# One group fewer through all experts in a routed mixture of experts

### What does this kernel compute?

```python
h = jnp.einsum('bti,bio->bto', x, W[cat_ids]) + b[cat_ids][:, None, :]
logits = jnp.einsum('btd,ed->bte', h, gate_w)
top_val, top_idx = jax.lax.top_k(logits, 2)
top_w = jax.nn.softmax(top_val, axis=-1)
y_all = jnp.einsum('btd,edm->btem', h, We)
y = jnp.sum(jnp.take_along_axis(y_all, top_idx[..., None], axis=2) * top_w[..., None], axis=2)
out = x + y
```

### What does the change do?

Only the first group is dense; the sixth is sparse. Its eight banks are spread over steps 2 to 9, and no bank stands in steps 10 to 12, behind the last step, or around the slot table. Two more tiles are sparse, so there are 57 slots and not 55. In the last step the gates of the last group are issued ahead of the ranks of the fifteenth. The store of the second dense group is gone.

```diff
-DENSE = (0, 5)
-DENSE_AT = {2: 1, 3: 1, 4: 1, 5: 1, 6: 1, 7: 1, 8: 1, 9: 1, 10: 1, 11: 1, 12: 1}
-
-LATE = 2
+DENSE = (0,)
+DENSE_AT = {2: 1, 3: 1, 4: 1, 5: 1, 6: 1, 7: 1, 8: 1, 9: 1}
...
                 load_slot(s)
-                if s == LOADS:
-                    store_dense(1)
...
-            for n in range(summed_banks, DENSE_BANKS):
-                add_bank(n)
             slot_low(0)
...
-                if g - 1 in SPARSE:
+                if g - 1 in SPARSE and g < GROUPS - 1:
                     ranks(g - 1)
                 if 0 <= g:
                     gates(g)
+                if g - 1 in SPARSE and g == GROUPS - 1:
+                    ranks(g - 1)
                 if g + 1 < GROUPS:
                     back(g + 1)
                 for _ in range(DENSE_AT.get(g, 0)):
                     dense(done)
                     done += 1
-            dense(done)
-            done += 1
             ranks(GROUPS - 1)
...
-            for n in range(done, DENSE_BANKS - LATE):
-                dense(n)
             flat = ps_turn[:].rearrange("p g k d -> p (g k d)")
...
-            for n in range(DENSE_BANKS - LATE, DENSE_BANKS):
-                dense(n)
             slot_turn(0)
```

More of the change, by code:

```diff
@@ L62, in build @@
     WE_STEP = E // len(WE_AT)
+    assert sum(DENSE_AT.values()) == DENSE_BANKS
     assert K * P == D and BT * T == P and TILES == G * GROUPS and K == 2 and GROUPS - 1 in SPARSE
```

### What did one profiled run look like?

How to read it: one execution, slowest core, us unless ns; L and a number is a source line. 1 busy time by engine, 2 the same in 40 slices (tenths; PEclk the granted TensorE clock), 3 DMA queues, 4 the chain that set the end, 5 groups by cost and what they waited for, 6 DMA issues and landing times.

```text
span 228.5 us, 6066 instructions
## 1 busy us (share of the span) xinstructions
PE 194.6 (85%) x1553; PEld 166.0 (73%) x1553; DVE 151.9 (66%) x680; ACT 60.1 (26%) x133; POOL 95.7 (42%) x170
## 2 busy tenths in 40 slices
PE   2634397999999999999696899999999999999920
PEld 1312165777777777777474799999999999999920
DVE  1301039966868777776886588888888888888830
ACT  3113038435333333333100122222222222222100
POOL 7200001354414444444740045656565656565650
PEclk9999998899999999999857999999999999999995
DMA  5999998789997899994344958777777776761000
GB/s 168 263 377 380 380 365 303 236 312 333 320 324 258 312 300 331 304 373 159 119 163 131 297 183 231 234 203 235 230 221 231 221 219 206 227 163 33 5 0 0
DMA packets 31234, 53.43 MB, mean 234 GB/s; under 512 B 4719, under 2 KB 11485, under 8 KB 31202
## 3 DMA queue, kind: packets, MB, share of 16 engines
q1 hardware_dynamic: 20018, 33.97, 48.2%
q0 software_dynamic: 4880, 11.09, 12.8%
q10 hardware_dynamic: 6304, 7.99, 10.7%
HBM read 37.73 MB, written 18.83 MB: 247 GB/s over the span
## 4 chain that ended last, share of the span: by engine, by line
PE 75%; DMA 9%; SPq 4%; DVE 4%; issue 3%; POOL 1%; POOLq 1%; ACT 0%
PE ps_exp L882 31%; PE ps_cond L801 12%; PE ps_exp L857 11%; PE ps_gate L821 6%; DMA w_sb<-W_dram 6%; PE ps_turn L784 3%; PE ps_back L812 3%; DMA rows<-x_dram 2%; PE ps_cond L794 2%; SPq L280 2%; PE ps_cond L866 2%; PE ps_back L866 2%; PE ps_turn L866 2%; POOL out_dram L429 1%; SPq L285 1%
## 5 line engine op out<-in xcount | busy, mean ns | idle before, releaser
L429 POOL DMA_INDIRECT out_dram<-acc,index x55 | 54.1, 983 | 49.2 <-DVE index L745 47.0
L882 PE MATMUL ps_exp<-we_hi,s_hi 128*128 x220 | 66.2, 301 | 1.0 <-DVE s_lo L736 1.0
L882 PE MATMUL ps_exp<-we_hi,s_lo 128*128 x220 | 61.5, 280 | 0.0
L882 PE MATMUL ps_exp<-we_lo,s_hi 128*128 x220 | 61.5, 279 | 0.0
L801 PE MATMUL ps_cond<-w_sb,x_turn 128*64 128x256 f32 x256 | 37.0, 420 | 10.8 <-DMA w_sb<-W_dram 10.8
L411 POOL DMA_INDIRECT rows_dram<-rows,place x28 | 27.6, 985 | 37.4 <-DVE place L600 33.2
L882 PEld LDWEIGHTS ps_exp<-we_hi,s_hi 128*128 128x128 f32 x220 | 41.5, 189 | 1.3 <-issue 1.2
L882 PEld LDWEIGHTS ps_exp<-we_lo,s_hi 128*128 128x128 f32 x220 | 41.6, 189 | 0.0
L882 PEld LDWEIGHTS ps_exp<-we_hi,s_lo 128*128 128x128 f32 x220 | 41.4, 188 | 0.0
L759 DVE SCALAR_TENSOR_TENSOR acc<-ps_exp,slot_rows 128x256 f32<-128x256 f32 x55 | 26.6, 483 | 13.6 <-PE ps_exp L882 13.6
L801 PEld LDWEIGHTS ps_cond<-w_sb,x_turn 128*64 128x64 f32 x256 | 18.6, 151 | 20.0 <-DMA w_sb<-W_dram 12.1
(11 more groups left out here) (139 smaller groups left out, 292.0 us busy)
## 6 DMA issues: line engine op xcount, KB each, us to landing
w_sb<-W_dram SPq DMA_DIRECT2D x64, 256.0 KB, 5.0
slot_rows<-rows_dram SPq DMA_DIRECT2D x55, 258.0 KB, 3.2
rows<-x_dram ACTq DMA_DIRECT2D x16, 256.0 KB, 5.6
rows_dram<-zeros ACTq DMA_DIRECT2D x1, 3612.0 KB, 20.9
we_f<-We_dram SPq DMA_DIRECT2D x8, 256.0 KB, 12.2
out_dram<-acc,index POOLq DMA_INDIRECT x55
out_dram<-acc_d SPq DMA_DIRECT2D x4, 128.0 KB
rows_dram<-rows,place POOLq DMA_INDIRECT x28, 5.8
```

What stands on the lines that cost most here:

```text
L429: pool.indirect_dma_start(out_rows, bass.IndirectOffsetOnAxis(ap=index[:, s % OUTS:s % OUTS + 1], axis=0), acc[:, s % OUTS, 1, :], None, b ...
L882: last = nc.tensor.matmul(ps_exp[n % BANKS][:, half * D:(half + 1) * D], h[:, j, k], w[:, k, bass.ds(c, D)], start=first, stop=(k == K - 1 ...
```

### What were the times without the change?

| | |
|---|---|
| median of 3 runs | 228.79 us (228.17 to 231.25) |
| the profiled execution | 230.27 us, its span 228.5 us |
| TensorE busy | 194.6 us (85%) |
| VectorE busy | 151.9 us (66%) |
| DMA share, 90 to 100 us | 0.95, at 307 GB/s, TensorE busy 10.00 of 10 us |
| DMA share, 140 to 160 us | 0.74, TensorE busy 20.00 of 20 us |
| granted clock, 90 to 110 us | 1.00 |
| granted clock, 110 to 118 us | 0.69 |
| granted clock, 118 to 130 us | 0.78 |
| dense banks ahead of the table's matmuls | 115.29 us, for 5.13 us |
| dense banks ahead of the first slot | 123.41 us, for 4.59 us |

### What happened to the run time?

Run time went up by 1.0%.

The changed kernel is about 1% slower: the ratio of its time to that of the kernel before is 1.0105 (95% interval 1.007 to 1.014). On the 229.58 us median of before (26 runs) that is 232.0 us, 2.4 us more; 1.7 us less were forecast. The plain median of the changed kernel is 233.77 us (230.0 to 240.47, 26 runs); it is higher because 17 of its 26 executions lay more than 1.5% above the fastest one (3 of 26 for the kernel before), and the ratio leaves such executions out. The profiled execution took 231.69 us with a span of 230.0 us, against 230.27 and 228.5 us before.

What follows compares the result with a forecast made beforehand. It took TensorE and nearly DMA to bound conditioning, then a serial table stretch, then TensorE-set slots. 3.3 + 1.6 - 2.7 - 0.3 - 0.7 - 2.9 = -1.7 us gave 227.1; predicted 227.0 us, 224.2 to 229.2 in 8 of 10 cases.

Steps and rivals of the forecast that it cites:

- Steps 10 to 12: Conditioning of the groups: three banks of 1.41 us removed, 2.7 us gained of 4.2, bounds 1 to 4.2.
- Around the table: Last turn of x to first slot: 0.3 us from gates, 0.7 from table matmuls, 2.9 before the first slot.
- given back by the clock: First slots: TensorE idle over 10 us without banks, so they start at half clock, costing about 1.6 us.
- the gates issued ahead of the ranks: Last step: exchanged gates give 0.3 us, since VectorE places the fifteenth group first.
- table matmuls that stand behind no banks: Slot table: its matmuls, inputs ready at 119.6 us but started at 120.42, gain 0.7 us.
- From the table to the first slot: Issue, landing, turn and split of the load: 5.4 us instead of 8.3 without banks, 2.9 us less.
- The slots: Slot loop, set by TensorE: two more slots at 1.63 us each add 3.3 us, fully on the path.
- strongest case for the other side: DMA holds weights back (0 to 0.5 us gained), half clock lasts twice as long: about 230.5 us.

### Why was the prediction wrong?

The forecast was 1.7 us less; 2.4 us more were measured. The main cause is that the eight banks taken away had been standing, for the most part, in time that TensorE has to wait anyway, while the slots put in their place stand on TensorE's path with nothing beside them: taking three banks out of steps 10 to 12 gave about nothing, and the slots grew by 4.4 us.

**Steps 10 to 12: forecast 2.7 us less, got 0.5 in these steps and 0.1 over the whole stretch.** This is the term that failed. The forecast's argument was that the weights land at 103.8 us and TensorE needs them at 106.65 us, so 2.7 us of the three banks' 4.2 can be gained. That looked at the weights only, and put the wait for x at nothing. x (256 KB a group) is loaded through ScalarE's queue, and its load is issued only about one step ahead of its use. The profile of the kernel before had the price, in its list of DMA issues:

```profile
rows<-x_dram ACTq DMA_DIRECT2D x16, 256.0 KB, 5.6
```

Between 70 and 100 us these loads took 6.1 us to land, and a step with a bank in it takes 5.6 us. From the issue of the last load to its use there were 6.8 us, with two banks of 1.41 us in between; without the two, 4.0 us are left (an estimate from these figures), less than any of these five loads took (5.4 to 6.4 us). In the changed kernel they took 6.3 us, and TensorE stood idle 2.9 us in all for x between 45 and 102 us, where before its matmuls never did. From the thirteenth to the sixteenth turn of x, which the three steps set, it took 16.23 us (82.63 to 98.86) against 16.76; from the sixth to the sixteenth 55.76 against 55.88.

Two runs show it from both sides. With three banks' work put back in these steps the kernel took 232.9 us, a ratio of 1.0127 (1.0054 to 1.0201), where 4.2 us more would have made 1.029; TensorE was idle for 0.2 us of the stretch. With half of the weights of the last six groups not loaded, and all multiplications kept, x landed after 4.6 us and the kernel took 228.9 us, 0.9948 (0.9868 to 1.0027). The Trainium skill, "Trainium Kernel Development and Optimization", Key Constraints, says that transfers issued from the SP, ACT and POOL queues all run on the same 16 DMA engines and interleave. The trace agrees: fewer bytes in SyncE's weights brought ScalarE's loads of x from 6.3 to 4.6 us. No run issued x earlier. The DMA share of the changed kernel was 0.98 between 45 and 100 us (0.91 before; the sixth group's 0.5 MB of scattered rows came on top) and 1.00 from 82.63 to 98.86 us, so I estimate that an earlier issue alone would give about 1 us of the 55.76; that is not shown.

One reading of the trace before was also too round: SyncE's issues were said to wait nowhere for TensorE, but between 60 and 100 us they did three times, for 2.1 us. It decided nothing here, since the weights were in time.

**Around the table: forecast 3.9 us less and 1.6 us given back by the clock, got about 2.8 and 1.9.** The shape was right. From the last turn of x to the table it became 0.5 us shorter; 1.0 was forecast, 0.3 for the gates issued ahead of the ranks, which no run tried alone, and 0.7 for table matmuls that stand behind no banks. With nothing to do, TensorE was at the half clock (granted 0.50 from 108.5 to 124.5 us), and the table's own matmuls took 1.50 us (117.05 to 118.55) against 0.93 before. From the table to the first slot it became 2.3 us shorter (2.9 forecast), since that slot waits until the third slot's rows have landed. The first two slots lasted from 124.51 to 129.70 us, 5.2 us, where two at the full clock take 3.3: 1.9 us. Multiplications that nothing reads, put where TensorE waits here, brought the table's matmuls back to 0.94 us in both kernels that had them, and gave no time: 1.0136 (1.0045 to 1.0227) in the changed kernel, and, in the changed kernel with three banks' work in steps 10 to 12 and the dense arrays at their old size, 1.0100 with them against 1.0099 without. They stood ahead of the first turns or the last ranks, which came later for it, so what the half clock costs the kernel as a whole is not shown by a time; the 1.9 us are from the rows.

**The slots: forecast 3.3 us, got 4.4.** The two slots cost what was said. But the pitch, the time from one slot to the next, rose from 1.622 to 1.644 us, and that on all of them: 1.1 to 1.2 us that the forecast didn't have. It comes from addresses: the dense groups' arrays had shrunk by 8.2 KB a partition and all that is allocated behind them had moved. With these arrays at their old size, and no instruction different, the pitch was 1.620 us, and again in two more kernels with the same placement.

**The end: 0.4 us more** behind the last slot's products; not followed up.

Without the first 43 us, where the two executions differ by 2.1 us ahead of any step that lost a bank, the stages sum to -0.1 - 0.5 - 2.3 + 6.2 + 0.4 = +3.7 us in the two profiles, and the ratio says +2.4 (1.6 to 3.2). The 6.2 us hold the 4.4 of the slots and the 1.9 of the clock. The difference between 3.7 and 2.4 is not explained; one profiled execution of each kernel can't settle it.

A cost that neither the forecast nor this profile has: in three other profiled kernels without work in steps 10 to 12 (one with multiplications only around the table, one with the dense arrays at their old size, one with half of the late weights) a wait of 1.0 to 1.7 us for x was followed by a fall to the half clock in the middle of the groups, and the `cond` matmuls of two tiles took 3.4 to 3.7 us and not 2.1. None of the three kernels with the banks' work in place shows it. So taking the banks out can cost 1.3 to 1.6 us there, in some executions.

The forecast's strongest case for the other side had DMA hold the weights back and the half clock last twice as long, and made 230.5 us of them; by its own terms the sum is 230.9 to 231.4 us. It was right that DMA eats the gain, but named the weights where it was x; the clock cost 1.9 us and not 3.2; and it lacked the slots' pitch. The measured 232.0 us lie outside the forecast's range, which ended at 229.2 us.

What stays open is how much a table stretch at the full clock throughout would be worth, how much an earlier load of x would, and how much of the 1.4 us of the old places reaches the total: the kernel with them alone took 232.6 us, 1.0107 (1.0031 to 1.0183).

### What carries over to other kernels?

Before work is moved from a stage that overlaps with DMA to one that doesn't, ask what the work cost where it stood: a stage in which TensorE is never idle and DMA is over 0.9 busy has two limits close together, and taking from one only uncovers the other. Look at every stream that the stage loads, not only at the largest, and compare the time from its issue to its landing with the time from its issue to its use, as that will be after the change. Work in a wait that TensorE has anyway is nearly free (0.5 us for 4.2 us here), as long as nothing that others wait for stands behind it; extra iterations of a loop that TensorE sets are paid in full. And if arrays change their size, compare the pitch of the inner loop before and after: it may move by a per cent with no instruction changed.

### What did the runs show of the hardware?

- The rate of a loop of matmuls hung on where its buffers lay in SBUF. With an 8.2 KB shift per partition the 12 products of a slot (start of the first to start of the last) took about 1.38 to 1.39 us in every place of the ring of ten load buffers; without it 1.35 to 1.38 us, and the same four places of the ten were the quick ones each time. The products themselves read the split operands, which had moved too, and the experts' matrices, which hadn't; they don't read the load buffers. The Trainium skill, "SBUF — State Buffer", Who interferes with whom, has the port pair shared by VectorE and GpSimd as the only point of contention. By that rule TensorE's products would wait for nobody; if what the addresses change is contention, the measurement decides, 1.644 against 1.620 us a slot. Whether it is contention, and with what, was not tried.
- The clock fell after TensorE's waits, and work ahead of a wait didn't keep it up. With multiplications up to about 122 us and then a wait until 126.1 us for a slot's rows, the granted clock still fell, from 127.3 to 130.7 us, while the slots' products were already running. In the groups' steps it fell after waits of 1.0 to 1.7 us for x in three kernels; in the changed kernel's own profile, with waits of 1.08, 0.41 and 1.45 us, it stayed at 1.00 until 108.5 us.
